# A six-layer decoder in one launch: self attention heads on 32-row groups, separate transfers for B and C rows, routing per batch, one PSUM ring

## The edit

1. Scans: the B row and the C row of a state come in two transfers, each with its own semaphores; a B row waits until the drive has read the buffer, a C row until the product with C has. The weights of the cross attention are loaded after the rows of batch 0, in eight parts, and folded part by part.
2. Self attention: q and k are laid out with 32 columns for a head (16 of them zeros), so that after the transposes each head has rows of its own; k is not masked any more. Scores are products of 16 rows, issued in pairs of heads on different row groups and banks.
3. Routing: softmax, slots and scatter are done for each batch by itself, for batches 0 to 2 beside the cross attention of batches 2 and 3. The shared expert is part of the list.
4. PSUM: four and three banks become one ring of seven. The list (ORDER) is rewritten; the scan of batch 0 stands earlier in it.

```diff
-        psum = Banks(ctx, nc, "psum", 4)
-        x_psum = Banks(ctx, nc, "x_psum", 3)
+        psum = Banks(ctx, nc, "psum", 7)
+        x_psum = psum
...
+            def scores(b, g, j0):
+                rows = [slice(32 * j, 32 * j + DH) for j in (j0, j0 + 1)]
+                pair = [psum.take(pe, "s1", b, 4 * g + j) for j in (j0, j0 + 1)]
+                for r, ps in zip(rows, pair):
+                    mm(ps[:, 0:P], q_feat[r, g, 0:P], k_feat[r, g, 0:P], start=True, stop=False)
+                for ps in pair:
+                    mm(ps[:, 0:P], ident_bf[:, :], mask_qk[:, :], start=False, stop=True)
+                for r, ps in zip(rows, pair):
+                    mm(ps[:, P:3 * P], q_feat[r, g, P:S], k_feat[r, g, :], start=True, stop=False)
+                for ps in pair:
+                    mm(ps[:, 2 * P:3 * P], ident_bf[:, :], mask_qk[:, :], start=False,
+                       stop=True).then_inc(*psum.filled.inc())
...
-                        mm(ps[:, :], q_feat[:, g // 2, 0:P], k_head[:, g % 2, :, 0:P], start=True, stop=False)
-                        mm(ps[:, :], ident_bf[:, :], causal.broadcast_to([P, 4, P]),
-                           start=False, stop=True).then_inc(*psum.filled.inc())
...
-                        for i in range(2):
-                            ps = psum.take(pe, "s1b", b, 2 * g + i)
-                            mm(ps[:, :], q_feat[:, g // 2, P:S], k_head[:, g % 2, 2 * i:2 * i + 2, :],
-                               start=True, stop=False)
...
-                        V.tensor_scalar(k_head[:, g % 2, j, :], k_feat[:, h // 8, :],
-                                        head_of[:, h % 8:h % 8 + 1], None,
-                                        ALU.mult).then_inc(*sg["khead_ready"].inc())
...
+            def load_fold(i):
+                heads, rows = slice(2 * i, 2 * i + 2), slice(2 * i * XD, 2 * (i + 1) * XD)
+                eng.dma_start(m_q[:, heads, :, :].rearrange("p h k d -> p (h k) d"),
+                              a["wx_q"][:, heads, :].rearrange("p h (k d) -> p (h k) d", k=KD)).then_inc(
+                                  *fold_loaded[i].inc(16))
+                eng.dma_start(wx_k[:, i, :], a["wx_k"][:, i, :]).then_inc(*fold_loaded[i].inc(16))
...
             def load_bc(b):
-                    if k >= NBC:
-                        sp.wait_ge(*seen(k - NBC))
-                    eng.dma_start(bc_all[:, k % NBC, :, :], bc_dram[:, n, b, :].partition_broadcast(P)).then_inc(
-                        *bc_loaded[k % NBC].inc(16))
+                for n in range(DS + 2):
+                    if n < DS:
+                        k = b * DS + n
+                        if k >= NBC:
+                            sp.wait_ge(*driven(k - NBC))
+                        eng.dma_start(bc_all[:, k % NBC, 0, :], bc_dram[0, n, b, :].partition_broadcast(P)).then_inc(
+                            *drive_rows[k % NBC].inc(16))
+                    if n >= 2:
+                        k = b * DS + n - 2
+                        if k >= NBC:
+                            sp.wait_ge(*seen(k - NBC))
+                        eng.dma_start(bc_all[:, k % NBC, 1, :], bc_dram[1, n - 2, b, :].partition_broadcast(P)).then_inc(
+                            *seen_rows[k % NBC].inc(16))
 
             load_bc(0)
+            for i in range(XKV):
+                load_fold(i)
+            load(xd_dram[0:T, :], a["zeros"], "zeroed")
             load_bc(1)
...
+            def route(b):                  # GpSimd's part; was one loop over all tiles at the end
+                for _ in range(STEPS["route"] - 1):
+                    yield
+                pool.wait_ge(*sg["slots_ready"].nth(b))
+                pool.wait_ge(*sg["zeroed"].nth(0, 16))
+                for t in range(2 * b, 2 * b + 2):
+                    G.indirect_dma_start(
+                        xd_dram, bass.IndirectOffsetOnAxis(ap=slot_u[:, 0, t:t + 1], axis=0),
+                        x_tok[:, t, :], None).then_inc(*sg[f"xd_scattered{b}"].inc(16))
+                yield
```

More of the change, by code:

```diff
@@ L130, in wait_ge @@
             self.passed[id(sem)] = value
-STEPS = {"ssm_front": 7, "attn0": 8, "ssm": DS + 7, "fold": 8, "moe0": 11, "attn1": 21, "xattn": 2 * (XH + 5) + 2}
+STEPS = {"ssm_front": 7, "attn0": 8, "ssm": DS + 7, "fold": 8, "moe0": 11, "attn1": 21, "xattn": 2 * (XH + 5) + 2,
+         "route": 5, "shared": 5}
 ORDER = """
[L138 to L167, removed]
@@ new lines @@
+    ssm_front 0 7, attn0 0 2, ssm 0 2, attn0 0 1, ssm 0 2, ssm_front 1 1, ssm 0 1, ssm_front 1 1, ssm 0 1,
+    attn0 0 1, ssm 0 2, attn0 0 2, ssm_front 1 1, ssm 0 2, attn0 0 1, ssm_front 1 2, ssm 0 1, attn0 0 1,
+    attn0 1 1, ssm 0 2, ssm_front 1 1, attn0 1 1, ssm 0 1, attn0 1 2, ssm_front 1 1, ssm_front 2 1,
+    attn0 1 1, ssm 0 1, fold 0 1, ssm 0 1, fold 0 2, ssm 0 3, ssm_front 2 1, attn0 1 1, ssm 0 2, attn0 1 1,
+    ssm_front 2 1, ssm 0 1, ssm_front 2 2, attn0 1 1, attn0 2 1, ssm 0 1, ssm_front 2 1, fold 0 1,
@@ new lines @@
+    attn0 2 1, ssm_front 2 1, fold 0 3, moe0 0 1, fold 0 1, ssm 1 1, moe0 0 1, ssm 1 1, moe0 0 3, ssm 1 1,
+    ssm_front 3 1, moe0 0 1, ssm 1 1, moe0 0 3, attn0 2 1, ssm 1 1, attn0 2 3, ssm_front 3 1, ssm 1 1,
+    attn0 2 1, moe0 0 1, attn0 2 1, ssm_front 3 2, moe0 0 1, ssm_front 3 1, attn0 3 1, ssm 1 1,
+    ssm_front 3 2, attn0 3 1, ssm 1 1, attn0 3 1, attn1 0 1, ssm 1 1, attn1 0 1, ssm 1 1, attn0 3 1,
+    ssm 1 1, attn1 0 5, ssm 1 1, attn1 0 1, ssm 1 1, attn1 0 1, ssm 1 1, attn1 0 2, ssm 1 1, attn1 0 1,
@@ L168 @@
+    route 3 2, shared 0 2, shared 1 1, route 3 2, shared 1 4
 """
@@ L284, in decoder @@
         w_o1 = one([KD, D])
-        qk_rot = one([2, 2 * D])
+        qk_rot = one([2, 4 * D])
         rot_b = one([2 * D])
-        q_feat = one([KD, S])
-        k_feat = one([KD, S])
-        k_head = one([2, 4, S])
+        q_feat = one([4, S])
+        k_feat = one([4, S])
         p_qk = one([2, 12, P])
@@ L342, in decoder @@
         w_2 = two([E, 3, D])
[L343 to L348, removed]
-        og = two([NT, D])
+        og = two([NT, D])
+        after_moe, _ = view_of(w_d[:, :, :].rearrange("p k c -> p (k c)"), KD * P)
+        w_g = after_moe([KD, E])
+        tri = after_moe([P], BF16)
+        ones = after_moe([P], BF16)
+        dump = after_moe([NT])
+        ebase = after_moe([E])
+        after_relu, _ = view_of(h_relu[:, :], S)
+        r8 = after_relu([8, 2, E])
+        r1 = after_relu([8, 2])
+        oh_bf = after_relu([NT, E], BF16)
+        slot_u = after_relu([2, NT]).bitcast(U32)
+        gate = after_relu([NT])
+        hs = state[:, :, :, :].rearrange("p n e s -> p n (e s)")
+        ws_2 = decay[:, :, :, :].rearrange("p n e s -> p (n e s)")[:, 0:3 * D].rearrange("p (c d) -> p c d", c=3)
         x5_feat = bc_all[:, :, :, :].rearrange("p a b c -> p (a b c)").rearrange("p (k t) -> p k t", k=KD)
@@ L409, in decoder @@
         block = ctx.enter_context(nc.Block())
[L412 to L413 removed]
+        loads = dict(ld_ssm=5, ld_attn0=3, ld_const=4, ld_x=1, ld_moe0=7, ld_mask=1, ld_ctx=1,
+                     ld_rope=1, ld_attn1=3, ld_w13=2, ld_w2=1, ld_shared=2, ld_route=5, ld_ws2=1)
         def loaded(name):
@@ L575, in attn1 @@
                 pe.wait_ge(*sg["qk_ready"].nth(2 * b + 1))
[L576 to L582, removed]
+                pe.wait_ge(*sg["pads_zeroed"].nth(0))
+                for name, c0 in (("q1t", 0), ("k1t", 2 * D)):
+                    for m in range(2):
+                        ps = psum.take(pe, name, b, m)
+                        for g in range(2):
+                            for h in range(2):
+                                ins = tr(ps[:, g * S + h * P:g * S + (h + 1) * P],
+                                         qk_rot[:, h, c0 + (2 * m + g) * P:c0 + (2 * m + g + 1) * P], ident[:, :])
+                        ins.then_inc(*psum.filled.inc())
                 yield
@@ L720, in xattn, with shared @@
                 yield
-            run_layers(ssm_front=ssm_front, attn0=attn0, ssm=ssm, moe0=moe0, attn1=attn1, fold=fold, xattn=xattn)
-            def to_features(t):
-                pe.wait_ge(*sg["x5_ready"].nth(t + 1))
+            def route(b):
+                pe.wait_ge(*sg["x5_ready"].nth(2 * b + 1))
                 pe.wait_ge(*seen(B * DS - 1))
-                turn("x5t", t, lambda h, k: x_tok[:, t + h, k * P:(k + 1) * P])
-            def route(name, tiles):
-                ps = psum.take(pe, name)
-                for i, t in enumerate(tiles):
-                    pe.wait_ge(*psum.empty("x5t", t // 2 * 2))
+                turn("x5t", b, lambda h, k: x_tok[:, 2 * b + h, k * P:(k + 1) * P])
+                yield
+                pe.wait_ge(*loaded("ld_route"))
+                pe.wait_ge(*psum.empty("x5t", b))
+                ps = psum.take(pe, "route", b)
+                for h in range(2):
                     for k in range(KD):
-                        ins = mm(ps[:, i * E:(i + 1) * E], x5_feat[:, k, t * P:(t + 1) * P], w_g[:, k, :],
```

(178 more changed lines are left out.)

210 lines of the change are left out of this document (93 added, 117 removed).

## The computation

```python
# x: (4, 256, 256), ctx: (4, 256, 128); everything float32
x = ln(x + attn(x))                    # layer 0: attention across the 4 batches, 16 heads of 16
x = ln(x + ssm(ctx, z=x))              # state space scan, 16 states, over 256 steps
x = ln(x + moe(x))                     # 8 experts, top 2, 16 hidden columns each
x = ln(x + causal_attn(x))             # self attention with rope, 16 heads of 16
x = ln(x + cross_attn(x, ctx, mask))   # 16 query heads of 128, 8 key heads
x = ln(x + moe_routed(x))              # 8 experts, top 1, capacity 128, plus a shared expert

def ssm_step(state, d_t, B_t, C_t, u_t):
    state = state * exp(d_t[..., None] * A) + (d_t * u_t)[..., None] * B_t[:, None, :]
    return state, einsum('ben,bn->be', state, C_t)

# self attention:  scores = einsum('bhqd,bhkd->bhqk', rope(q), rope(k)) / 4, causal, softmax
# last layer:      eidx = argmax(softmax(x @ Wg)); pos = place of the token in its expert's list,
#                  counted over all tokens; kept if pos < 128
```

## The kernel as it stood

| | |
|---|---|
| time, median of 3 runs (lowest to highest) | 720.91 us (720.63 to 721.31) |
| the profiled execution's own time, and its span | 723.94 us, 722.1 us |
| PE busy | 597.3 us (83%) |
| PEld busy | 429.6 us (59%) |
| DVE busy | 451.8 us (63%) |
| ACT busy | 420.8 us (58%) |
| POOL busy | 102.0 us (14%) |
| mean granted TensorE clock | 0.912 of full speed |
| moved by DMA | 45.15 MB, mean 63 GB/s |

### One profiled run, no edit

The page is one execution under the profiler, slowest core; times in us unless marked ns, Lnnn a source line. Parts: engine busy times, 40 slices in busy tenths (PEclk is TensorE's granted clock), DMA queues, the critical chain, the costliest instruction groups (busy, mean ns, idle before and its releaser), DMA issues.

```text
span 722.1 us, 8898 instructions
## 1 busy us (share of the span) xinstructions
PE 597.3 (83%) x2932; PEld 429.6 (59%) x2932; DVE 451.8 (63%) x1141; ACT 420.8 (58%) x1090; POOL 102.0 (14%) x99
## 2 busy tenths in 40 slices
PE   4666578643777999999999999999998999997970
PEld 2443144321444668777687667678776888654970
DVE  2676789999988788887789977553234222322216
ACT  3573365542364299996697995488874877410210
POOL 0000011424210102232032230000000000040005
PEclk9897588955998899999999999999999999998995
DMA  8734323124000312331033200000005300411013
GB/s 313 297 71 80 71 52 61 36 38 103 1 0 1 84 26 55 65 62 42 7 59 58 49 6 1 1 0 1 1 1 199 166 1 1 196 52 65 24 37 116
DMA packets 27454, 45.15 MB, mean 63 GB/s; under 512 B 4200, under 2 KB 24448, under 8 KB 26496
## 3 DMA queue, kind: packets, MB, share of 16 engines
q1 hardware_dynamic: 26064, 41.34, 20.9%
q0 software_dynamic: 768, 2.10, 1.0%
q10 hardware_dynamic: 576, 1.15, 0.5%
HBM read 41.30 MB, written 4.33 MB: 63 GB/s over the span
## 4 chain that ended last, share of the span: by engine, by line
PE 57%; DVE 14%; ACT 5%; issue 4%; DMA 3%; POOL 2%; POOLq 0%; SPq 0%; DVEq 0%; ACTq 0%
PE o_psum L683 8%; PE x_psum L692 8%; PE x_psum L701 7%; PE x_psum L716 7%; PE x_psum L710 3%; PE psum L796 3%; PE x_psum L745 3%; PE psum L443 3%; PE psum L621 2%; DVE state L968 2%; DMA bc_all<-bc_dram 2%; PE psum L803 1%; PE psum L615 1%; PE psum L604 1%; ACT arena_two L1251 1%
## 5 line engine op out<-in xcount | busy, mean ns | idle before, releaser
L1251 ACT ACTIVATE arena_two<-x_psum 128x256 f32<-128x256 f32 (+1 forms) x224 | 95.9, 442 | 58.6 <-PE x_psum L692 27.0
L968 DVE TENSOR_TENSOR_SCAN state<-decay,drive 128x512 f32<-128x512 f32 x64 | 79.7, 1245 | 0.3 <-ACT decay L1330 0.3
L1142 DVE CUSTOM_DVE_ANT_0 arena_two<-x_psum,arena_two 128x256 f32<-128x256 f32 x128 | 49.1, 420 | 47.6 <-PE x_psum L701 47.3
L1330 ACT ACTIVATE decay<-delta,a_neg 128x255 f32<-128x255 f32 x128 | 57.5, 503 | 28.5 <-DVE state L968 28.5
L1555 POOL TENSOR_TENSOR y_sum<-y_sum,state 128x512 f32<-128x512 f32 x42 | 57.4, 1366 | 111.6 <-DVE state L976 111.3
L701 PE MATMUL x_psum<-ctx_t,arena_two 128*128 128x256 f32 x256 | 67.2, 385 | 3.6 <-ACT arena_two L1251 3.6
L683 PE MATMUL o_psum<-arena_two 128*128 128x256 f32 x256 | 67.0, 384 | 1.6 <-ACT arena_two L1251 1.1
L716 PE MATMUL x_psum<-xx_feat,arena_two 128*128 128x256 f32 x256 | 66.4, 382 | 2.1 <-ACT xx_feat L1251 2.1
L692 PE MATMUL x_psum<-arena_two 128*128 128x256 f32 x256 | 66.2, 381 | 0.3 <-ACT arena_two L1251 0.2
L1445 ACT ACTIVATE arena_two<-arena_two 128x256 f32<-128x256 f32 x128 | 63.3, 499 | 0.1
L1429 ACT ACTIVATE arena_two<-arena_two 128x256 f32<-128x256 f32 x128 | 57.8, 503 | 4.2 <-DVE arena_two L1133 4.2
(11 more groups left out here) (217 smaller groups left out, 1044.2 us busy)
## 6 DMA issues: line engine op xcount, KB each, us to landing
bc_all<-bc_dram SPq DMA_DIRECT2D x64, 256.0 KB, 4.6
arena_one<-in_w SPq DMA_DIRECT2D x2, 2816.0 KB, 14.6
arena_two<-in_w SPq DMA_DIRECT2D x1, 3072.0 KB, 10.2
arena_two<-in_wx_q SPq DMA_DIRECT2D x1, 2048.0 KB, 10.2
arena_two<-in_wx_o SPq DMA_DIRECT2D x1, 2048.0 KB, 16.7
arena_one<-in_x_t SPq DMA_DIRECT2D x1, 1024.0 KB, 6.2
x_tok<-in_x SPq DMA_DIRECT2D x1, 1024.0 KB, 8.4
delta<-xd_dram SPq DMA_DIRECT2D x1, 1024.0 KB, 5.4
```

What stands on the lines that cost most here:

```text
L968: V.tensor_tensor_scan(state[:, k % NSTATE, :, :].rearrange("p e s -> p (e s)"), decay[:, k % NB, :, :].rearrange("p e s -> p (e s)"), dri ...
L1142: V.tensor_tensor_reduce(px[:, j, qt, :], ps[:, qt * S:(qt + 1) * S], mask_add[:, b, :], -XSCALE, 3e38, ALU.add, ALU.min, x_nmax[:, j, qt: ...
L1251: return A(dst, src, ACT.Copy).then_inc(*(signal or sg["act_step"]).inc())
L1330: A(decay[:, k % NB, et, 1:], delta[:, et, b, 1:], ACT.Exp, scale=a_neg[:, et, n:n + 1]).then_inc(*sg["decay_ready"].inc())
```

## On the chip

New time over old: 0.9576, so faster.

| | before | after |
|---|---|---|
| time, median (lowest to highest) | 721.11 us (720.63 to 721.68, 4 runs) | 690.68 us (688.37 to 692.36, 4 runs) |
| ratio to before, 95% interval | | 0.9576, 0.9546 to 0.9605 |
| span of the profiled execution | 722.1 us | 688.3 us |
| PE busy | 597.3 us | 583.3 us |
| DVE busy | 451.8 us | 451.5 us |

The account below looks back on a forecast made before the run. VectorE was taken to set the pace, not full, up to about 140 us, and TensorE to bound from 300 us. Front 15, middle 5 and end 8 sum to 28 us of 720.9: about 693 us, between 676 and 710.

Parts of the forecast that it names:

- the split: Front, scans: separate B and C row transfers remove 12 us of the drives' 13.4 us idle for rows.
- the end: After the cross attention: routing per batch takes the scatter off TensorE's path, about 4 + 3 + 1, 8 us.
- the earlier start: Front: rows no longer queue behind the cross attention's weights, so the scan starts earlier, 3 us.
- the middle: Self attention scores on TensorE: paired products gain half of the ideal 21 us, less 5, giving 5 us.
- The front: Up to about 140 us, VectorE's scans: 12 us from separate row transfers plus 3 for the earlier start, 15 us.
- the ideal 21 us: Score products holding TensorE about 42 us: halved if pairs on different rows and banks truly overlap.
- Feared: Slower case: cross attention queues behind score banks, pairs don't overlap, weights delay batch 1; 10 us each, near 728 us; chance 0.08.

## Afterwards

### Why the prediction was right, and where its sizes were off

The main cause of the 30.4 us is a wait that went and work that moved. First, the scans no longer wait for their B rows (14.4 of the 16.6 us were in front of the drives of batch 0): the kernel before with nothing but separate transfers for B and C rows took 705.91 us, 14.8 us less, and its drives idled 0.9 us instead of 16.6. Second, the routing and the scatters moved beside the cross attention: the stretch from the last cross attention product to the experts fell from 48.9 to 34.6 us, 14.3 us, of which 4.7 are idle time of TensorE and 9.6 its busy time. With the routing of three batches put back behind the cross attention the kernel took 717.67 us, with 60.8 us in that stretch; the routings follow each other there, where the kernel before had one for all, so this shows that their place decides, and not how much of the 14.3 us is theirs alone. 14.8 and 14.3 make 29.1; all other parts together, new list, place of the weights, rows of the scores and bank ring, net about 1 us. That remainder is a difference, not a run, and uncertain by some 3 us. The traces agree: up to the last cross attention product the kernel after is 20.2 us ahead of the kernel before, and the one with the split alone 17.3, so that all the rest gains 2.8 us up to there.

That the forecast of 28 us came so close is partly luck. The split (12 forecast, 14.8 measured) and the end (8 forecast, 14.3 measured) were counted too low, and the 8 us of the earlier start (3) and the middle (5) are not to be found beyond those 1 to 3 us.

- **The front gains 15 us because the drives stop waiting for rows: right in its mechanism.** 12 us were counted for the split and 3 for the earlier start; the split alone measured 14.8. A B row is free as soon as the drive has read it, so its transfer is on its way two steps earlier, and a time of 2.9 us from issue to landing (4.6 us for both rows in one) fits between. Put back into one transfer in the kernel after, the rows cost 10.2 us.
- **The earlier start: right in direction, and bound up with the list.** With the weights ahead of the rows again, the kernel after took 696.87 us, 6.2 us more, as much as its first drive came later (33.8 instead of 27.6 us). But the list needs those transfers: in the kernel before, with the list alone, VectorE stood idle for 10.98 us in front of the first drive and the time was 730.02 us, 8.9 us worse. VectorE takes its steps in the order of the list, so a step that is named before its data can be there holds up all that stands behind it. And not all of the earlier start arrives: the cross attention begins 31.9 us earlier than before and ends 20.2 us earlier, with more work in it.
- **The middle gains 5 us by paired scores: this term failed, on TensorE and in the time.** Forecast were half of the ideal 21 us, less 5 for transposes and weight loads. Four records of 256 columns hold TensorE for 0.63 us instead of 0.92 in the kernel whose score products take all 128 rows, a factor of 1.46 where two was the ideal. By these spans (four records of 128 columns hold it for 0.42 us) the scores take 128 x 0.158 + 128 x 0.105 = 33.7 us instead of the 42 counted before; doubled transposes of q and k take 32 more records of 0.11 us back, 3.5 us. But the sum left out the masks, which are now 128 products instead of 48 and take 0.22 us for two where 16-row products follow, instead of 0.11: with them two heads take 1.40 us instead of 1.50, over 32 pairs 3 us, which the transposes take back. The Trainium skill, "TensorE: Matmul & The Clock Gate", part 3, says that products on different row groups run concurrently and gives 3.07 times for four of them; the trace agrees that they overlap, with 1.46 for two of 256 columns. What was missed too is the clock: the kernel with all 128 rows, whose products take longer (and whose scores are sums over four heads), took 687.19 us, 3.5 us less, with TensorE at 2.4 GHz for most of a stretch of 34 us that it spent at 1.2 GHz with 16 rows. VectorE's saving vanished as well: it lost the 18.4 us of masked keys and is busy for 451.5 us, as before, since the maxima now come in smaller pieces (44.5 us in 128 reductions, 32.5 in 48 before) and the routing in four parts. No run has the old scores in the kernel after, so the time of this part by itself stays open.
- **The end gains 8 us: right, and too small, with 14.3 measured.** The hole of 4.25 us for the scatter, and the 3 us of slower products behind it, are gone as foretold; left out was that TensorE's share in the routing of three batches leaves the end too, and fits beside the cross attention for about 1.5 us (378.9 us without it, 380.4 with it).
- **Feared: a single ring in which the cross attention queues behind score banks, pairs that do not overlap, and weights that hold up batch 1.** None shows. The stretch of all four cross attentions has 6.8 us without a TensorE product (10.9 before), and with the split undone or the weights moved it keeps its 380.4 us within 1.3. It is longer than the 368.7 us before, but by work and not by waits. The ring alone was not tried.

### What to carry to other kernels

When one transfer fills two things that are read at different times, free and fill them apart: the one that is read early can be on its way while the other is still in use, and on an engine that is full this wait was paid in full at the end (15.7 us of waits, 14.8 us of time). Count a saving with all that is issued beside it: the pairs of scores gained, their masks and transposes gave it back. Before reordering work in front of a transfer, look at when its data can be there; a list that ran ahead of the data cost 8.9 us here. Chains of small operations that nothing hid cost twice, once as a hole in TensorE (2.6 to 3.2 us for each batch) and once as the slower clock behind it (0.86 over the stretch); beside a stage that is bound by TensorE those of three batches cost 1.5 us.

### What the runs showed of the hardware

TensorE stayed at its lower level, 1.2 GHz (granted clock 0.50), from 167.5 to 201.6 us although it had a product running all the time from 178 to 201 us (23.00 of 23.00 us busy). Products of 16 rows took 8.7 of these 23 us, other products the rest. With all 128 rows in the score products instead of 16, and the same instructions otherwise, it was at 1.2 GHz only from 177 to 180 us, and at 2.4 GHz for the rest, with less busy time (20.61 of 23.00 us). In the traces of the three other kernels with 16 rows (rows in one transfer, weights ahead, routing late) the same stretch at 1.2 GHz lasts 31 to 34 us too. So having a product on the engine all the time did not bring the clock up here, and the change of the score products made the difference. A second dip, 324.5 to 331.3 us, is gone with all rows as well, but also in the kernel with the weights ahead, which has 16 rows, so it says nothing of them.

The Trainium skill, "TensorE: Matmul & The Clock Gate", part 1, says that the gate follows how busy TensorE has been recently. With busy time as the profile counts it (23.00 of 23.00 us at a granted clock of 0.50), the trace does not agree. Whether it is the rows used or the values in them was not separated.

Few rows alone do not make a product shorter: two records of 8 rows and 256 columns held TensorE for 0.63 us (322.76 to 323.39 us in the kernel after), as long as the two of 128 rows before them (322.13 to 322.76). The gain of the 16-row scores came with pairs on different rows.
